# The place of the second pair of maxima in the slot order of the attentions

## The chip, the cores and the metric

The kernel runs on one core of a Trainium2 chip. The metric is the device time of one execution in microseconds.

## The reference, cut to what matters

Four layers run over x of 4 sequences x 512 tokens x 128. Three of them hold an attention with 16 heads of 8; the first is causal, the second has a linear bias, the third has one more key and query. The change touches these three alone.

```python
# layer 1, causal
scores = jnp.einsum('bhqd,bhkd->bhqk', q, k) * scale
scores = jnp.where(causal, jnp.asarray(-jnp.inf, scores.dtype), scores)
attn = jax.nn.softmax(scores, axis=-1)
out = jnp.einsum('bhqk,bhkd->bhqd', attn, v)
...
# layer 2
scores = jnp.einsum('bhtd,bhsd->bhts', q, k) * scale + bias[None]
w = jax.nn.softmax(scores, axis=-1)
y = jnp.einsum('bhts,bhsd->bhtd', w, v)
...
# layer 3
attn = jax.nn.softmax(dots / temperature, axis=-1)
out = jnp.einsum('bhij,bhjd->bhid', attn, v)[:, :, :n, :]
```

## The kernel before

An attention is cut into 16 units (a sequence and four heads), and a unit into 8 jobs (a tile of 128 rows and two of the four heads). Scores are computed twice: once with queries on the partitions, for the row maxima, which VectorE reduces, and once with keys on the partitions, for the exponentials, which ScalarE takes, and the value products, which TensorE accumulates. The negated maxima of a unit are transposed by TensorE ("turned") and go by DMA into the rows of the score operands, so maxima run 12 jobs ahead of scores. All engines walk the same slots t: TensorE issues the maxima of job t + 12, the scores of job t, in some odd slots a turned or an output product, and in every odd slot the value products of a tile (128 keys, four heads) whose exponentials belong to the two slots before. The PSUM banks 0 to 3 are a ring of two pairs, used in program order by maxima, turned and output products; banks 4 to 6 hold one score product each in turn, and a score product waits until the exponential of three products earlier has ended; bank 7 holds the values. In the causal attention the widths go from 128 to 512, in the others all are 512.

Of the kernel before, what the change touches and what calls it, by code (L numbers as in the profile page):

```python
# [136 lines left out]
def build_program(nc, args, out):  # L137
    ctx = ExitStack()
    with ctx:
# [3 lines left out]
        def sem(name):  # L143
            return ctx.enter_context(nc.semaphore(name))
# [27 lines left out]
        def bank(i):  # L172
            return PS[:, i, :]
# [116 lines left out]
        ring_filled, ring_free, scored, exped = (sem(n) for n in ("ring_filled", "ring_free", "scored", "exped"))  # L290
# [12 lines left out]
        def max_job(t):  # L303

            return t + LEAD if t + LEAD < JOBS else None

        def turned_unit(t):

            n = t + LEAD - 9
            return n // 8 if n >= 0 and n % 8 == 0 and n // 8 < UNITS else None  # L310

        def exp_job(t):
            return t if 0 <= t < JOBS else None

        def value_block(t):

            return t // 2 - 1 if t % 2 == 1 and 0 <= t // 2 - 1 < UNITS * CT else None

        def output_unit(t):
            return (t - 11) // 8 if t >= 11 and (t - 11) % 8 == 0 else None  # L320

        def slots():
            return range(-LEAD, JOBS + 4)

        ring_use, ring_freed, score_use = {}, [], {}
        uses_of_scores = freed = 0
        for a in range(3):
            for t in slots():  # L330
                job, turned, ex, done = max_job(t), turned_unit(t), exp_job(t), output_unit(t)
                if job is not None:
                    ring_use[a, "max", job] = len(ring_freed)
                    ring_freed.append((ring_free, freed + 1))
                    freed += 1
                if ex is not None:
                    score_use[a, ex] = uses_of_scores
                    uses_of_scores += 2
                if turned is not None:
                    ring_use[a, "turned", turned] = len(ring_freed)  # L340
                    freed += 1
                    ring_freed.append((ring_free, freed))
                if done is not None:
                    ring_use[a, "output", done] = len(ring_freed)
                    freed += 1
                    ring_freed.append((ring_free, freed))

# [165 lines left out]
        def tensor_program():  # L513
# [119 lines left out]
            def attention(a):  # L633
                o = ATT[a]
# [10 lines left out]
                def ring_banks(kind, n):  # L645
                    use = ring_use[a, kind, n]
                    if use >= 2:
                        pe.wait_ge(*ring_freed[use - 2])
                    return 2 * (use % 2)
# [21 lines left out]
                def turned(u):  # L671
                    b = ring_banks("turned", u)
                    pe.wait_ge(max_low, a * UNITS + u + 1)
                    pe.transpose(PS[0:32, b, 0:64].bitcast(BF16), nmp[:].rearrange("p i r q -> p (i r q)"), bf["ident"][:]
                                 ).then_inc(ring_filled, 1)
# [28 lines left out]
                def output(u):  # L704
                    b = ring_banks("output", u)
                    pe.wait_ge(evacuated, a * UNITS + u + 1)
                    for j in range(CT):
                        mm = pe.transpose(PS[:, b, j * P:(j + 1) * P], oT[:, j * P:(j + 1) * P], ident)
                    mm.then_inc(ring_filled, 1)

                for t in slots():
                    job, block = max_job(t), value_block(t)
                    if job is not None:
                        maxima(job)
                    if exp_job(t) is not None:
                        scores(t)
                    if turned_unit(t) is not None:
                        turned(turned_unit(t))
                    if output_unit(t) is not None:
                        output(output_unit(t))  # L720
                    if block is not None:
                        values(block)

# [181 lines left out]
            ternary_weights()  # L905
            layer0()
            attention(0)
            out_and_route1()
            routing1()
            shared_expert()  # L910
            experts1()
            combine_and_prep()
            attention(1)
            layer2_bias()
            layer2()
            attention(2)
            out_and_route3()
            gates3()
# [223 lines left out]
        def vector_program():  # L1142
# [160 lines left out]
            def attention(a):  # L1303
                o = ATT[a]

                def maxima(job):
                    u, qt, rp = job // 8, job % 8 // 2, job % 2
                    use, k = ring_use[a, "max", job], a * UNITS + u
                    nk = (qt + 1) * P if o["causal"] else S
                    if job % 8 == 0 and k >= 2:  # L1310
                        vec.wait_ge(max_low, k - 1)
                    vec.wait_ge(ring_filled, use + 1)
                    vec.tensor_reduce(negm[:, u % 2, 2 * rp:2 * rp + 2, qt], PS[:, 2 * (use % 2):2 * (use % 2) + 2, 0:nk],  # L1313
                                      AX.X, ALU.max, negate=True).then_inc(ring_free, 1)

                def void_maxima(u):
                    vec.wait_ge(*ring_freed[ring_use[a, "max", 8 * u + 7]])
                    vec.wait_ge(*V.at(u // G, "p3.vs"))
                    vec.scalar_tensor_tensor(negm[:, u % 2], void_score[:, u // G * CT:(u // G + 1) * CT, u % G * R:(u % G + 1) * R].rearrange("p q r -> p r q"),
                                             -1.0, negm[:, u % 2], ALU.mult, ALU.min).then_inc(void_low, 1)  # L1320

                def turned(u):
                    k, use = a * UNITS + u, ring_use[a, "turned", u]
                    if k >= NB:
                        vec.wait_ge(max_row[u % NB], 16 * (k // NB))
                    vec.wait_ge(ring_filled, use + 1)
                    vec.tensor_copy(mT[:, u % NB, :], PS[0:32, 2 * (use % 2), 0:64].bitcast(BF16)).then_inc(ring_free, 1)

                def output(u):
                    use = ring_use[a, "output", u]  # L1330
                    acc = bank(2 * (use % 2)).rearrange("p (x d) -> p x d", d=32)
                    if u > 0:
                        vec.wait_ge(*ring_freed[ring_use[a, "output", u - 1]])
                    elif a > 0:
                        vec.wait_ge(*ring_freed[ring_use[a - 1, "output", UNITS - 1]])
                    vec.wait_ge(ring_filled, use + 1)
                    if o["void"]:
                        vec.wait_ge(void_part, u + 1)
                        vec.tensor_tensor(total[:], acc[:, :, 0:HD + 1], void_add[:, u % 2].rearrange("p q r d -> p (q r) d"), ALU.add
                                          ).then_inc(void_added, 1)  # L1340
                        vec.wait_ge(void_added, u + 1)
                        acc = total
                    vec.reciprocal(rden[:].unsqueeze(2), acc[:, :, HD:HD + 1]).then_inc(inverted, 1)
                    vec.wait_ge(inverted, a * UNITS + u + 1)
                    vec.tensor_tensor(lanes[u // G].O[:, :, u % G * 32:u % G * 32 + 32].rearrange("p j (r d) -> p j r d", r=R),
                                      acc[:, :, 0:HD].rearrange("p (j r) d -> p j r d", r=R),
                                      rden[:].rearrange("p (j r) -> p j r", r=R).unsqueeze(3).broadcast_to([P, CT, R, HD]),
                                      ALU.mult).then_inc(ring_free, 1)

                for t in slots():  # L1350
                    if max_job(t) is not None:
                        maxima(max_job(t))
                        if o["void"] and max_job(t) % 8 == 7:
                            void_maxima(max_job(t) // 8)
                    if turned_unit(t) is not None:
                        turned(turned_unit(t))
                    if output_unit(t) is not None:
                        output(output_unit(t))

            def out_and_route1():  # L1360
                for beat, c in wave(4, 1):
# [456 lines left out]
        tensor_program()  # L1818
        scalar_program()
        vector_program()  # L1820
        gpsimd_program()

# [97 lines left out]
```

## Time and profile before

| | before |
|---|---|
| time, median of 3 runs | 1441.0 us (1439.8 to 1442.6) |
| the profiled execution: time | 1442.09 us |
| its span | 1440.8 us |
| TensorE busy | 1149.3 us (80%) |
| VectorE busy | 792.3 us (55%) |
| ScalarE busy | 642.9 us (45%) |
| GpSimd busy | 209.8 us (15%) |
| share of TensorE in the chain that ended last | 68% |
| L1313, maxima reduced on VectorE, 384 times | 404.8 us |
| L1008, exponentials on ScalarE, 768 times | 362.7 us |
| L686, score products on TensorE, 768 times | 234.1 us |
| L700, value products on TensorE, 1536 times | 185.8 us |
| L664, products for the maxima on TensorE, 768 times | 145.7 us |

Busy time is the sum over an engine's instructions, within the span of one profiled execution. The chain is followed back from the last instruction, at each step to what released it. Matmuls overlap, so the time from one start to the next says more than the length of one.

### The profile page before, as it was taken

The page shows a single profiled execution, that of the slowest core. Times are in us where ns is not written, and L with a number is a line of the kernel's source. Part 1 is how long each engine was busy: PE and PEld are TensorE (multiplying, and loading weights), DVE is VectorE, ACT ScalarE, POOL GpSimd, SP SyncE. Part 2 cuts the span into 40 slices and gives each one's busy share as a digit, 9 for nine tenths or more (in the row PEclk, how much of TensorE's full clock was granted, in tenths as well). Part 3 has the DMA queues.
Part 4 walks back from the last instruction along what each step waited for, and adds up shares of the span by engine and source line. Part 5 has one row for each costly group of instructions (what it writes and reads, how often), then busy time and mean ns, then how long its engine had stood idle before and what let it go on. Part 6 is the DMA issues. An engine that isn't in the chain of part 4 may idle for free.

```text
span 1440.8 us, 18254 instructions
## 1 busy us (share of the span) xinstructions
PE 1149.3 (80%) x6881; PEld 572.1 (40%) x6881; DVE 792.3 (55%) x1496; ACT 642.9 (45%) x1228; POOL 209.8 (15%) x360
## 2 busy tenths in 40 slices
PE   2798589998477990337999998968999963899994
PEld 1366334444454660112333335641222233455553
DVE  4975667674431012258888833377888824333334
ACT  2766336665123430113777764425777740221210
POOL 3225300000162007200000012100111121000001
PEclk9899879999688995566999999988999975799998
DMA  6301632223211202343222100362222020000001
GB/s 167 97 1 36 207 105 91 84 90 109 86 38 53 65 28 54 97 147 108 72 71 72 61 2 0 84 200 76 74 74 75 31 91 0 0 0 1 0 0 30
DMA packets 74415, 96.40 MB, mean 67 GB/s; under 512 B 9578, under 2 KB 55199, under 8 KB 73543
## 3 DMA queue, kind: packets, MB, share of 16 engines
q1 hardware_dynamic: 66934, 88.84, 19.4%
q0 software_dynamic: 2144, 3.76, 1.0%
q10 hardware_dynamic: 5248, 2.62, 0.6%
q8 instruction: 55, 0.90, 0.3%
q14 instruction: 34, 0.27, 0.1%
HBM read 68.08 MB, written 30.41 MB: 68 GB/s over the span
## 4 chain that ended last, share of the span: by engine, by line
PE 68%; DVE 15%; ACT 6%; POOL 5%; issue 4%; SPq 1%; DMA 1%; POOLq 0%; ACTq 0%; DVEq 0%
PE PS L520 14%; PE PS L686 12%; PE PS L700 11%; PE PS L664 7%; PE PS L525 5%; PE PS L901 4%; PE PS L802 3%; DVE negm L1313 3%; DVE X L1163 2%; POOL rs L1646 2%; PE PS L796 2%; PE PS L689 2%; POOL arena L1731 2%; PE PS L667 2%; PE PS L516 2%
## 5 line engine op out<-in xcount | busy, mean ns | idle before, releaser
L1313 DVE TENSOR_REDUCE negm<-PS 128x2 f32<-128x1024 f32 (+3 forms) x384 | 404.8, 1089 | 108.7 <-PE PS L664 61.6
L1008 ACT ACTIVATE arena<-PS 128x512 f32<-128x512 f32 (+3 forms) x768 | 362.7, 549 | 194.8 <-PE PS L689 121.9
L686 PE MATMUL PS<-arena 128*128 128x512 bf16 (+3 forms) x768 | 234.1, 364 | 13.5 <-ACT arena L1008 5.3
L700 PE MATMUL PS<-arena,VPAD 128*32 128x512 f32 (+3 forms) x1536 | 185.8, 554 | 0.1
L664 PE MATMUL PS<-arena 32*128 32x512 bf16 (+3 forms) x768 | 145.7, 382 | 29.3 <-DVE negm L1313 15.7
L664 PEld LDWEIGHTS PS<-arena 32*128 32x128 bf16 x768 | 36.6, 92 | 221.0 <-issue 92.1
L520 PE MATMUL PS<-arena,VPAD 128*128 128x512 f32 x256 | 121.6, 612 | 0.9 <-DVE arena L1607 0.8
L686 PEld LDWEIGHTS PS<-arena 128*128 128x128 bf16 x768 | 69.7, 98 | 123.0 <-issue 60.3
L520 PE MATMUL PS<-arena,W 128*128 128x512 f32 x200 | 108.0, 672 | 11.1 <-ACT arena L929 6.9
L925 ACT COPY arena<-PS 128x512 f32<-128x512 f32 x48 | 27.8, 583 | 173.2 <-PE PS L516 172.4
L1124 ACT ACTIVATE arena<-PS 128x512 f32<-128x512 f32 x64 | 38.2, 597 | 145.7 <-PE PS L520 145.7
L1614 DVE TENSOR_TENSOR arena<-PS,arena 128x512 f32<-128x512 f32 x64 | 44.3, 692 | 102.6 <-PE PS L520 91.3
L516 PE MATMUL PS<-c_ident,X 128*128 128x128 f32 x80 | 17.1, 352 | 101.8 <-DVE X L1163 101.8
L525 PE MATMUL PS<-W,arena 128*128 128x128 f32 x672 | 89.9, 294 | 8.0 <-DVE arena L1255 3.9
L525 PEld LDWEIGHTS PS<-W,arena 128*128 128x128 f32 x672 | 85.7, 208 | 22.1 <-ACT arena L936 10.9
L1776 POOL CAST nmp<-negm 128x16 bf16<-128x16 f32 x48 | 9.4, 196 | 545.9 <-DVE negm L1313 366.8
L1163 DVE TENSOR_SCALAR X<-arena,mv,rs 128x128 f32<-128x128 f32 x128 | 40.6, 381 | 67.4 <-POOL rs L1646 67.4
L1644 POOL TENSOR_SCALAR va<-mv 128x4 f32<-128x4 f32 x36 | 8.2, 227 | 449.3 <-DVE mv L1156 449.2
L901 PE MATMUL PS<-VPAD,arena 128*128 128x128 f32 x512 | 64.7, 280 | 0.8 <-DVE arena L1614 0.8
L520 PEld LDWEIGHTS PS<-arena,VPAD 128*128 128x128 f32 x256 | 46.5, 195 | 46.3 <-issue 43.9
L901 PEld LDWEIGHTS PS<-VPAD,arena 128*128 128x128 f32 x512 | 60.3, 192 | 11.5 <-issue 9.0
L520 PEld LDWEIGHTS PS<-arena,W 128*128 128x128 f32 x200 | 37.3, 211 | 59.0 <-ACT arena L929 27.9
(257 smaller groups left out, 1422.8 us busy)
## 6 DMA issues: line engine op xcount, KB each, us to landing
arena<-score_q SPq DMA_DIRECT2D x48, 288.0 KB
arena<-score_k SPq DMA_DIRECT2D x48, 288.0 KB
arena<-max_parts SPq DMA_DIRECT2D x48, 256.0 KB
max_parts<-arena SPq DMA_DIRECT2D x36, 256.0 KB
arena<-fixed_rows SPq DMA_DIRECT2D x6, 896.0 KB
score_k<-arena SPq DMA_DIRECT2D x36, 128.0 KB
score_q<-arena SPq DMA_DIRECT2D x12, 384.0 KB
slots_x<-zeros SPq DMA_DIRECT2D x1, 2560.0 KB, 11.6
```

Source lines behind the costliest of these rows:

```text
L516: t = pe.transpose(PS[:, b, j * P:(j + 1) * P], src[:, j, :], ident)
L520: pe.matmul(bank(b), w, x, start=True, stop=True).then_inc(*T.did(c, name))
L525: mm = pe.matmul(PS[:, b, j * D:(j + 1) * D], lhs(f, j), rhs(f), start=(f == 0), stop=(f == nf - 1))
L664: mm = pe.matmul(PS[:, b + i, 0:nk], MQ[s][rows, qt * P:(qt + 1) * P], MK[s][rows, 0:nk], start=True, stop=True)
L686: mm = pe.matmul(PS[:, b, q0:S], OK[s][:, r, kt * P:(kt + 1) * P], OQ[s][:, r, q0:S], start=True, stop=True)
L700: mm = pe.matmul(PS[32 * r:32 * r + 32, 7, q0:S], VP[:, u, kt, r, :], PB[:, kt % 2, r, q0:S], start=(kt == 0), stop=True, skip_group_check ...
L802: mm = pe.matmul(PS[:, L.A if j < 4 else L.B, j % 4 * D:j % 4 * D + D], L.eh[:, f, j * P:(j + 1) * P], W2E[:, e, f, :], start=(f == 0), st ...
L901: mm = pe.matmul(PS[:, L.B, j * D:(j + 1) * D], L.h2[:, f, j * P:(j + 1) * P], DN3[:, e, f, :], start=(e == 0 and f == 0 and j == 0), stop ...
L1008: act.activation(PB[:, kt % 2, r, q0:S], PS[:, 4 + use % 3, q0:S], ACT.Exp, scale=slope(u % G, r) if o["slope"] else 1.0).then_inc(exped, 1)
L1163: t = vec.tensor_scalar(dst[:, j, :], src[:, j, :], L.mv[:, j, 0:1], L.rs[:, j:j + 1], ALU.subtract, ALU.mult)
L1313: vec.tensor_reduce(negm[:, u % 2, 2 * rp:2 * rp + 2, qt], PS[:, 2 * (use % 2):2 * (use % 2) + 2, 0:nk], AX.X, ALU.max, negate=True).then_ ...
L1614: vec.tensor_tensor(L.h2[:, f, :], bank(L.A), L.gate[:, f, :], ALU.mult).then_inc(*V.did(c, f"e{e}.h{f}"))
```

## The change

In an odd slot the maxima of an odd job no longer stand first. They come behind the scores and the turned or output product, directly ahead of the value products, in TensorE's order; VectorE reduces them behind the turned copy or the output; and the ring of bank pairs is numbered in that order. Even slots are as they were.

```diff
--- before.py
+++ after.py
@@ -322,6 +322,13 @@
         def slots():
             return range(-LEAD, JOBS + 4)
 
+        def slot_uses(job, turned, done):
+
+            last = job is not None and job % 2 == 1
+            first = [("max", job)] if job is not None and not last else []
+            return (first + [("turned", turned)] * (turned is not None) + [("output", done)] * (done is not None)
+                    + [("max", job)] * last)
+
 
 
         ring_use, ring_freed, score_use = {}, [], {}
@@ -329,19 +336,11 @@
         for a in range(3):
             for t in slots():
                 job, turned, ex, done = max_job(t), turned_unit(t), exp_job(t), output_unit(t)
-                if job is not None:
-                    ring_use[a, "max", job] = len(ring_freed)
-                    ring_freed.append((ring_free, freed + 1))
-                    freed += 1
                 if ex is not None:
                     score_use[a, ex] = uses_of_scores
                     uses_of_scores += 2
-                if turned is not None:
-                    ring_use[a, "turned", turned] = len(ring_freed)
-                    freed += 1
-                    ring_freed.append((ring_free, freed))
-                if done is not None:
-                    ring_use[a, "output", done] = len(ring_freed)
+                for kind, n in slot_uses(job, turned, done):
+                    ring_use[a, kind, n] = len(ring_freed)
                     freed += 1
                     ring_freed.append((ring_free, freed))
 
@@ -710,7 +709,8 @@
 
                 for t in slots():
                     job, block = max_job(t), value_block(t)
-                    if job is not None:
+                    last = job is not None and job % 2 == 1
+                    if job is not None and not last:
                         maxima(job)
                     if exp_job(t) is not None:
                         scores(t)
@@ -718,6 +718,8 @@
                         turned(turned_unit(t))
                     if output_unit(t) is not None:
                         output(output_unit(t))
+                    if last:
+                        maxima(job)
                     if block is not None:
                         values(block)
 
@@ -1348,14 +1350,18 @@
                                       ALU.mult).then_inc(ring_free, 1)
 
                 for t in slots():
-                    if max_job(t) is not None:
-                        maxima(max_job(t))
-                        if o["void"] and max_job(t) % 8 == 7:
-                            void_maxima(max_job(t) // 8)
+                    job = max_job(t)
+                    last = job is not None and job % 2 == 1
+                    if job is not None and not last:
+                        maxima(job)
                     if turned_unit(t) is not None:
                         turned(turned_unit(t))
                     if output_unit(t) is not None:
                         output(output_unit(t))
+                    if last:
+                        maxima(job)
+                        if o["void"] and job % 8 == 7:
+                            void_maxima(job // 8)
 
             def out_and_route1():
                 for beat, c in wave(4, 1):
```

## Rows read from the trace of the kernel before

**Rows 1.** Windows: a steady slot pair of the third attention; busy us and instructions of each engine, clock.
```profile
1051.46:1054.24 2.78, 2.78 (x21) 0.66 (x18) 2.36 (x3) 2.07 (x5) 0.00 (x0) 1.00 0.35 113
```

**Rows 2.** Timeline of that pair: start, length, engine, line; idle before and releaser bracketed.
```profile
1052.27 2.06 ACT L1008 ACTIVATE arena<-PS 128x512 f32<-128x512 f32 x4 [0.71 <-PE PS L686]
1052.32 0.39 PE L664 MATMUL PS<-arena 32*128 32x512 bf16 x2
...
1052.64 0.67 PE L686 MATMUL PS<-arena 128*128 128x512 bf16 x2
1052.91 0.10 PEld L686 LDWEIGHTS PS<-arena 128*128 128x128 bf16 x1 [0.18 <-ACT arena L1008]
```

**Rows 3.** Timeline of a steady slot pair of the second attention.
```profile
725.62 2.06 ACT L1008 ACTIVATE arena<-PS 128x512 f32<-128x512 f32 x4 [0.89 <-PE PS L689]
...
726.33 0.38 PE L686 MATMUL PS<-arena 128*128 128x512 bf16 x1
```

**Rows 4.** TensorE's waits, third attention (950 to 1166 us): total, times, longest.
```profile
PE PS L664 <- DVE negm L1313: 7.1, 10, 1.4
```

## The prediction

> In a steady pair of slots of the third attention TensorE is busy all 2.78 us, VectorE 2.36 and ScalarE 2.07 [rows 1]: TensorE's own order sets the pace. The change adds and removes no work; it takes one pair of maxima (0.32 us from its first product to the next score product [rows 2]) out from between the score products.
>
> That pair now fills a wait. There are three score banks and four score products in a slot pair, so the fourth needs the first exponential to have ended. ScalarE starts at 1052.27 and takes 2.06/4 = 0.52 us each, so the first ends at 1052.79, and the fourth score product loads at 1052.91, already released by ScalarE [rows 2]. Its time hangs on the first score product alone, which doesn't move. So the fourth product stays where it is, TensorE idles ahead of it, and the maxima come behind it: the value products start 0.32 us later, 64 x 0.32 = 20 us. In the second attention the first exponential ends at 725.62 + 0.52 = 726.14, which frees the fourth product at about 726.26 against 726.33 now [rows 3]: 0.07 us comes back, 0.25 stays, 64 x 0.25 = 16 us. For the first attention, with smaller products of the same pattern, I estimate the same 16 us. Sum: 52 us.
>
> Against it stand TensorE's waits for maxima's banks, 7.1 us in the third attention [rows 4]. The new ring order puts the turned maxima or the output between the two maxima, which should remove some of that; but VectorE now gets a unit's last maxima later, behind the output, and the turned maxima may wait a few tenths of a us. I take off 4 us net. The value products wait for exponentials of the pair before, long done, so nothing is gained in front of them.
>
> The strongest way to no slowdown: if the fourth score product's bank came free in time, so that the maxima merely changed places, only the removed bank waits would be left, at most 7 us, 1434 us.
>
> I predict 1489 us, range 1470 to 1501; faster 0.03, within 0.2% 0.03, slower 0.94.

## The result

| | before | after |
|---|---|---|
| time, median of 8 runs each | 1441.3 us (1439.8 to 1445.4) | 1501.6 us (1500.1 to 1502.8) |
| ratio, 95% interval | | 1.0412 [1.040, 1.0424] |
| span of the profiled execution | 1440.8 us | 1499.2 us |
| first attention, first score product to last output product | 161.2 us | 182.4 us (+21.2) |
| second attention, the same | 198.1 us | 214.4 us (+16.3) |
| third attention, the same | 189.8 us | 210.8 us (+21.0) |
| score products on TensorE: idle before them, put down to the exponentials | 5.3 us | 47.6 us |

The change makes the kernel slower by 60 us (by 4.1%), 12 us more than forecast and 0.6 us beyond the upper end of the range. The three attentions lengthen by 58.5 us in the two traces, and the spans differ by 58.4, so nothing of note happens elsewhere.

The windows of the three attentions after the change (stretch, length, then busy us of TensorE, weight loads, VectorE, ScalarE, GpSimd; granted clock; DMA share; GB/s):

```profile
194.20:376.60 182.40, 167.77 (x1562) 75.00 (x1563) 105.12 (x160) 101.45 (x272) 6.22 (x30) 0.99 0.22 74
685.90:900.30 214.40, 199.47 (x1334) 63.52 (x1333) 151.85 (x162) 142.81 (x273) 11.15 (x34) 0.98 0.15 53
1018.50:1229.30 210.80, 185.98 (x1075) 49.38 (x1076) 156.48 (x190) 143.06 (x288) 24.15 (x80) 0.99 0.15 52
```

The granted clock in these stretches was 0.99, 0.98 and 0.98 before, and TensorE's instruction counts differ by one at most: neither a slower TensorE nor more work. In the third attention TensorE is busy 185.98 us, as before (186.00), in a stretch 21 us longer: what grew is idle time. In the first and the second its busy time grew as well, from 158.11 to 167.77 and from 195.44 to 199.47 us; the last section says why that is no added work.

Three groups of the page before (exponentials, score products, maxima), then the same three of the page after (busy us and mean ns of one, then idle time before them and what ended it):

```profile
L1008 ACT ACTIVATE arena<-PS 128x512 f32<-128x512 f32 (+3 forms) x768 | 362.7, 549 | 194.8 <-PE PS L689 121.9 <-PE PS L686 67.3
L686 PE MATMUL PS<-arena 128*128 128x512 bf16 (+3 forms) x768 | 234.1, 364 | 13.5 <-ACT arena L1008 5.3 <-issue 5.1 <-DMA arena<-mT 2.8
L664 PE MATMUL PS<-arena 32*128 32x512 bf16 (+3 forms) x768 | 145.7, 382 | 29.3 <-DVE negm L1313 15.7 <-DVE VPAD L1182 4.8 <-DVE VPAD L1184 4.2
...
L1010 ACT ACTIVATE arena<-PS 128x512 f32<-128x512 f32 (+3 forms) x768 | 359.2, 548 | 245.8 <-PE PS L688 158.2 <-PE PS L685 83.7
L685 PE MATMUL PS<-arena 128*128 128x512 bf16 (+3 forms) x768 | 230.1, 363 | 55.0 <-ACT arena L1010 47.6 <-issue 4.4 <-DMA arena<-mT 2.8
L663 PE MATMUL PS<-arena 32*128 32x512 bf16 (+3 forms) x768 | 144.4, 381 | 30.8 <-DVE negm L1315 17.1 <-DVE VPAD L1186 4.9 <-DVE VPAD L1184 4.8
```

ScalarE's exponentials are as long as they were (548 against 549 ns) and ScalarE waits more, not less; yet the score products now wait 47.6 us for it, where they waited 5.3. The maxima's waits for VectorE hardly changed (15.7 and 17.1 us).

A steady slot pair (an even slot and the odd slot behind it) of the third attention after the change, timeline; it answers to [rows 2]:

```profile
1097.60 0.09 PEld L663 LDWEIGHTS PS<-arena 32*128 32x128 bf16 x2 [0.84 <-issue]
...
1097.93 0.82 PE L685 MATMUL PS<-arena 128*128 128x512 bf16 x3
1098.41 2.07 ACT L1010 ACTIVATE arena<-PS 128x512 f32<-128x512 f32 x4 [1.03 <-PE PS L685]
1099.06 0.10 PEld L685 LDWEIGHTS PS<-arena 128*128 128x128 bf16 x1 [0.81 <-ACT arena L1010]
1099.07 0.39 PE L685 MATMUL PS<-arena 128*128 128x512 bf16 x1 [0.32 <-ACT arena L1010]
...
1099.39 0.39 PE L663 MATMUL PS<-arena 32*128 32x512 bf16 x2
1099.71 0.16 PEld L699 LDWEIGHTS PS<-arena,VPAD 128*32 128x32 f32 x8 [0.23 <-ACT arena L1010]
...
1100.70 0.09 PEld L663 LDWEIGHTS PS<-arena 32*128 32x128 bf16 x2 [0.84 <-issue]
```

Three score products run through (x3), 1097.93 to 1098.75. The fourth then stands until the first exponential (1098.41 + 0.52 = 1098.93) has given its bank back, and TensorE idles 0.32 us. It loads 1.46 us after the pair's first product; before, it did so after 1.45 us. The odd maxima, 0.32 us, come behind it, and the pair lasts 3.10 us instead of 2.78. The window of this pair, to be set beside [rows 1]:

```profile
1097.60:1100.70 3.10, 2.78 (x20) 0.65 (x16) 2.45 (x3) 2.07 (x4) 0.00 (x0) 1.00 0.45 128
```

TensorE's 2.78 us of work are still there, plus 0.32 us of nothing. The bank pair of the odd maxima had long been free (VectorE had begun to reduce their forerunners at 1096.72, for about 1.3 us, so until about 1098.0), but they didn't pass the stalled score product. The Trainium skill, "TensorE: Matmul & The Clock Gate", section "The mechanism", says the same of matmuls in general, that they keep a strict order and none is moved ahead of another; this trace agrees.

### The profile page after: what moved, and what is told of

The parts are those of the page before. It is cut to its first block, busy times and chain, and to the rows that moved or that the text cites. A ratio compares the mean times of both kernels' runs of the same rounds, so it can differ in the third digit from the quotient of the medians.

```text
span 1499.2 us, 18254 instructions
## 1 busy us (share of the span) xinstructions
PE 1161.6 (77%) x6881; PEld 573.8 (38%) x6881; DVE 800.6 (53%) x1496; ACT 641.7 (43%) x1228; POOL 209.0 (14%) x360
## 4 chain that ended last, share of the span: by engine, by line
PE 60%; DVE 16%; ACT 12%; issue 5%; POOL 5%; SPq 1%; DMA 1%; ACTq 0%; POOLq 0%; DVEq 0%
PE PS L519 14%; PE PS L699 10%; PE PS L685 8%; PE PS L663 7%; ACT arena L1010 6%; PE PS L524 5%; DVE negm L1315 4%; PE PS L903 4%; PE PS L804 3%; PE PS L798 2%; POOL rs L1652 2%; POOL arena L1737 2%; PE PS L666 2%; PE PS L515 2%; DVE X L1165 2%
## 5 line engine op out<-in xcount | busy, mean ns | idle before, releaser
L1315 DVE TENSOR_REDUCE negm<-PS 128x2 f32<-128x1024 f32 (+3 forms) x384 | 414.7, 1091 | 110.4 <-PE PS L663 51.1
L685 PE MATMUL PS<-arena 128*128 128x512 bf16 (+3 forms) x768 | 230.1, 363 | 55.0 <-ACT arena L1010 47.6
L663 PE MATMUL PS<-arena 32*128 32x512 bf16 (+3 forms) x768 | 144.4, 381 | 30.8 <-DVE negm L1315 17.1
L524 PE MATMUL PS<-W,arena 128*128 128x128 f32 x672 | 86.1, 286 | 8.7 <-DVE arena L1257 4.4
L524 PEld LDWEIGHTS PS<-W,arena 128*128 128x128 f32 x672 | 82.0, 200 | 22.6 <-ACT arena L938 10.9
L1165 DVE TENSOR_SCALAR X<-arena,mv,rs 128x128 f32<-128x128 f32 x128 | 37.5, 356 | 67.4 <-POOL rs L1652 67.4
```

What stands on the lines that cost most here:

```text
L524: mm = pe.matmul(PS[:, b, j * D:(j + 1) * D], lhs(f, j), rhs(f), start=(f == 0), stop=(f == nf - 1))
L663: mm = pe.matmul(PS[:, b + i, 0:nk], MQ[s][rows, qt * P:(qt + 1) * P], MK[s][rows, 0:nk], start=True, stop=True)
L685: mm = pe.matmul(PS[:, b, q0:S], OK[s][:, r, kt * P:(kt + 1) * P], OQ[s][:, r, q0:S], start=True, stop=True)
L1165: t = vec.tensor_scalar(dst[:, j, :], src[:, j, :], L.mv[:, j, 0:1], L.rs[:, j:j + 1], ALU.subtract, ALU.mult)
```

## The experiments

Theory: the fourth score product of a slot pair waits for a PSUM bank that the first exponential frees; the odd maxima used to fill that wait. Rival: maxima handed to VectorE later, or the new ring order, in which turned maxima and outputs come between the two maxima, cost the time.

### The first exponential at half width, in the changed kernel

```diff
-  act.activation(PB[:, kt % 2, r, q0:S], PS[:, 4 + use % 3, q0:S], ACT.Exp,
+  q1 = q0 + (S - q0) // 2 if rp == 0 and i == 0 else S
+  act.activation(PB[:, kt % 2, r, q0:q1], PS[:, 4 + use % 3, q0:q1], ACT.Exp,
```

> The changed kernel, with only the first of the four exponentials of a slot pair taken over half its columns (the other half of those weights is left out, so work is left out here). Main theory, that the fourth score product waits for this exponential and nothing stands in front of it any more: a 512-column exponential lasts 0.52 us and a 256-column one 0.30, so the wait shrinks by 0.2 us in the second and third attention and by 0.05 to 0.2 in the first, about 13 + 13 + 8 us; expected 1468 us (1460 to 1476). Rival, that the time comes from the new ring order and from maxima reaching VectorE later: neither is touched, so it stays at 1500 us.

Measured 1467.7 us, ratio to before 1.0174 [1.0151, 1.0197] (in the comparison that this run and the next three share, the kernel before took 1443.6 us). About 34 us of the 60 are gone. A group of its page, then its timeline in the third attention:

```profile
L685 PE MATMUL PS<-arena 128*128 128x512 bf16 (+3 forms) x768 | 229.4, 362 | 21.0 <-issue 4.9 <-ACT arena L1011 4.7 <-DMA arena<-mT 2.7
...
1055.90 1.31 PE L685 MATMUL PS<-arena 128*128 128x512 bf16 x4
...
1056.39 0.87 ACT L1011 ACTIVATE arena<-PS 128x256 f32<-128x256 f32 x2 [1.77 <-PE PS L685]
1056.82 0.10 PEld L685 LDWEIGHTS PS<-arena 128*128 128x128 bf16 x1 [0.60 <-ACT arena L1011]
```

The fourth product loads 0.92 us after the first score product started, not 1.13 as above: it moved by 0.21 us, about what the exponential lost (385 ns instead of 602 on average, by its trace). TensorE's idle time before the score products fell from 55.0 to 21.0 us, which is the 34 us. Neither the ring nor VectorE's order was touched, and the maxima still wait 17.7 us for VectorE, so the rival doesn't explain these 34 us.

### The same half exponential in the kernel before

The same edit.

> The kernel before, with the same first exponential of each slot pair taken over half its columns (work is left out as in the run beside it). Main theory: here the maxima fill the time, the fourth product waits 0.06 us at most, so no more than 4 to 5 us come off: expected 1437 us (1434 to 1441). If ScalarE's length itself set the pace in either kernel, this would gain as much as the changed kernel does, 30 us.

Measured 1436.7 us against 1443.6, ratio 0.9958 [0.9941, 0.9974]: 6 to 7 us, a little more than the 4 to 5 expected. The same shortening is worth 34 us where nothing stands before the fourth product, and 6 to 7 where the maxima do.

### The odd maxima between the third and the fourth score product

```diff
 # kernel before, TensorE, abridged; ring and VectorE as before
-maxima(odd job); scores(t)
+scores(t, between=odd job)
 ...
 for i in range(2):
+    if i == 1 and between is not None:
+        maxima(between)
     r, b = 2 * rp + i, score_bank(score_use[a, job] + i)
```

> The kernel before, with the odd maxima of a slot pair moved behind its third score product and ahead of its fourth. Main theory: the maxima again stand in front of the fourth product and fill the wait for its bank; expected 1441 us (1435 to 1447). Rival, that maxima handed to VectorE later cost the time by themselves: they come 0.27 us later of the 0.9 us that the change moves them, so about a third of the 60 us, 1459 us.

Measured 1443.7 us against 1443.6 for the kernel before in the same comparison, ratio 0.9996 [0.9979, 1.0014]. Its timeline, third attention:

```profile
1052.83 0.39 PE L664 MATMUL PS<-arena 32*128 32x512 bf16 x2
...
1053.15 0.82 PE L688 MATMUL PS<-arena 128*128 128x512 bf16 x3
...
1053.90 0.09 PEld L664 LDWEIGHTS PS<-arena 32*128 32x128 bf16 x2 [0.42 <-issue]
...
1054.29 0.10 PEld L688 LDWEIGHTS PS<-arena 128*128 128x128 bf16 x1 [0.29 <-ACT arena L1011]
...
1055.61 0.39 PE L664 MATMUL PS<-arena 32*128 32x512 bf16 x2
```

Three score products go first, as in the changed kernel, and the maxima stand 0.21 us later than before (1.07 against 0.86 us into the pair); the pair lasts 2.78 us again. The fourth product loads 1.46 us into the pair (1054.29), as in the changed kernel, but with the maxima ahead of it. From the changed kernel this one differs in the ring and in VectorE's order as well; the last run below shares both with this one and has the maxima behind the fourth product.

### The new ring and VectorE order alone

```diff
 # changed kernel, TensorE, order of an odd slot, abridged
-scores(t); turned; output; maxima(odd job); values
+turned; output; maxima(odd job); scores(t); values
```

> The changed kernel with its ring order and VectorE order kept (turned maxima and output ahead of the odd maxima), but in TensorE's order the odd maxima again ahead of the third score product; the turned or output product stands ahead of them. Main theory: the fourth product's wait is filled again, and what is left is the 0.15 us that a product for maxima needs behind the turned one, 45 times: expected 1446 us (1438 to 1453). Rival, that the new ring and VectorE order cost the time: 1490 us or more.

Measured 1478.4 us, ratio 1.0242 [1.0219, 1.0266]: both expectations miss, mine by 32 us. The trace shows why, in the third attention:

```profile
1081.84 0.39 PE L663 MATMUL PS<-arena 32*128 32x512 bf16 x2
...
1082.70 0.39 PE L663 MATMUL PS<-arena 32*128 32x512 bf16 x2
...
1084.62 0.39 PE L663 MATMUL PS<-arena 32*128 32x512 bf16 x2
...
1088.19 0.39 PE L663 MATMUL PS<-arena 32*128 32x512 bf16 x2
...
1089.83 0.20 DVE L1334 COPY mT<-PS 32x128 bf16<-32x128 bf16 x1
...
1089.97 0.39 PE L663 MATMUL PS<-arena 32*128 32x512 bf16 x2 [0.57 <-DVE negm L1320]
```

Pairs without a turned or output product last 2.78 us (1081.84 to 1084.62), so the ring order costs nothing there. In the others the odd maxima now use the banks that the pair's even maxima have just filled, and TensorE waits 0.57 us (turned) or 0.22 us (output) for VectorE to reduce those. That is a wait this edit itself makes: in the changed kernel two more score products stand in between. So this run doesn't say what the changed order of the turned and output products costs there; the next one does.

### The odd maxima behind the scores, but ahead of the turned and output products

```diff
 # kernel before, TensorE, order of an odd slot, abridged; ring and VectorE as before
-maxima(odd job); scores(t); turned; output; values
+scores(t); maxima(odd job); turned; output; values
```

> The kernel before (its ring order and VectorE order too), with the odd maxima of a slot pair moved in TensorE's order behind all four score products, but still ahead of the turned or output product. Main theory: the wait for the fourth bank stands unfilled as in the changed kernel, so nearly the whole loss is there. Of the rest, the 0.15 us behind a turned product (45 times, 7 us) and the third attention's 3.5 us of waits for VectorE go, and the next even maxima wait about 0.4 us in the turned slots of the second and third attention for the odd maxima's banks (30 times, 12 us): expected 1504 us (1497 to 1511). Rival, that the turned and output products ahead of the odd maxima cost what they cost in the run with the ring order alone (35 us): 1470 us.

Measured 1506.0 us, ratio 1.045 [1.0413, 1.0486]. Two groups of its page:

```profile
L686 PE MATMUL PS<-arena 128*128 128x512 bf16 (+3 forms) x768 | 229.7, 363 | 55.0 <-ACT arena L1011 47.5 <-issue 4.5 <-DMA arena<-mT 2.7
...
L664 PE MATMUL PS<-arena 32*128 32x512 bf16 (+3 forms) x768 | 144.0, 380 | 37.0 <-DVE negm L1316 24.3 <-DVE VPAD L1185 4.7 <-DVE VPAD L1187 4.0
```

With the old ring and VectorE order the whole loss is there, with 47.5 us of waits for exponentials (47.6 in the changed kernel). From the kernel with the maxima between the third and the fourth score product (1443.7 us), this one differs in TensorE's order alone. The maxima wait 24.3 us for VectorE here and 17.1 us in the changed kernel. The intervals of the two ratios meet (1.0413 to 1.0486, and 1.040 to 1.0424): putting the turned and output products ahead is worth nothing, or a few us, and doesn't cause the loss.

## Why the prediction was right on the cause and short on the size

**The main cause.** TensorE's order sets the pace, and one pair of products for the maxima was moved out of a wait that it had filled. A slot pair (an even slot and the odd slot behind it) has four score products but three score banks; the fourth needs the first exponential to have ended. In the third attention it loads about 1.46 us into the pair whatever stands before it. With the maxima in front TensorE had work up to then (pair 2.78 us); with the maxima behind it idles 0.32 us and does them afterwards (3.10 us). Score products' waits for exponentials rose from 5.3 to 47.6 us, and the kernel from 1441.3 to 1501.6 us. With the maxima put between the third and the fourth score product, and all else as before, the kernel took 1443.7 us beside 1443.6; with the maxima behind all four, and all else as before, 1506.0 us beside 1440.7. With the first exponential of each pair taken over half its columns (the other half left out), the changed kernel took 1467.7 us, 34 less, and the old one 1436.7 beside 1443.6, only 6 to 7 less. One run settles nothing: with the changed kernel's ring and VectorE order, but the turned or output product and the odd maxima put ahead of the third score product, it took 1478.4 us, as that order makes waits of its own, 0.57 us before the maxima of a pair with a turned product.

**The step that said that the fourth score product stays where it is and that the value products start later, by 0.32 us in the third attention and 0.25 in the second: right.** Steady pairs went from 2.78 to 3.10 and from 2.94 to 3.21 us (+0.32, +0.27). A steady pair of the second attention, before (two lines) and after:

```profile
724.76 0.39 PE L664 MATMUL PS<-arena 32*128 32x512 bf16 x2
...
727.70 0.39 PE L664 MATMUL PS<-arena 32*128 32x512 bf16 x2
...
764.18 0.39 PE L663 MATMUL PS<-arena 32*128 32x512 bf16 x2
...
767.39 0.39 PE L663 MATMUL PS<-arena 32*128 32x512 bf16 x2
```

The kernel before had shown the bare wait: the maxima run 12 jobs ahead of the scores, so at the end of each attention six slot pairs have no maxima left to issue. There, its timeline reads

```profile
1151.92 0.82 PE L686 MATMUL PS<-arena 128*128 128x512 bf16 x3
...
1153.06 0.39 PE L686 MATMUL PS<-arena 128*128 128x512 bf16 x1 [0.32 <-ACT arena L1008]
```

which is the pattern of the changed kernel, 0.32 us included.

**Counting 64 slot pairs per attention: too many.** Those same six pairs have no maxima to move, so 58 count. With the measured 0.32 and 0.27 us a pair that is 18.6 us in the third attention and 15.7 in the second, where 20 and 16 had been put.

**The estimate that the first attention, with its smaller products, would lose the same 16 us as the second: mis-sized, it was 21.2 us.** The causal maxima have mask products as well, which move with them. Narrow as it is, a pair of 128-column maxima with its masks delays the value products by 0.37 us (306.55 to 306.92 us after the change), more than a 512-column pair without masks does:

```profile
306.55 0.23 PE L663 MATMUL PS<-arena 32*128 32x128 bf16 x2
...
306.92 0.16 PEld L699 LDWEIGHTS PS<-arena,VPAD 128*32 128x32 f32 x8
```

A unit of four slot pairs went from 10.03 to 11.56 us, +0.38 us a pair on average.

**Taking off 4 us net, because the new ring order would remove waits for the maxima's banks: wrong.** The 7.1 us (10 waits) of such waits were read from a window that began at 950 us. The first score product of that attention comes at 979.7 us, and all ten lie ahead of it, none behind: they belong to the lead-in, in which the maxima run alone, ahead of the first scores, and TensorE waits for VectorE. The lead-in of the changed kernel has 6.4 us of them, and behind it 3.5 us of new ones came (next point). There was nothing to take off.

**The remark that the turned maxima might wait a few tenths of a us: the place was right, the wait was another, and it had no term of its own in the sum.** Turned maxima are those that TensorE transposes, once in eight jobs. Slot pairs with such a product grew more than the rest. In the third attention such a pair went from 2.91 to 3.62 us, +0.71 instead of +0.32:

```profile
1092.70 0.22 PE L673 MATMUL PS<-b_ident,nmp 128*32 128x128 bf16 x1
...
1093.19 0.39 PE L663 MATMUL PS<-arena 32*128 32x512 bf16 x2 [0.27 <-DVE negm L1315]
```

It is the odd maxima that wait there, 0.27 us, for the even ones to be reduced, since VectorE is late from the output of the slot pair before. Thirteen such waits make the 3.5 us. The turned product in front of them costs another 0.26 us (from the fourth score product to these maxima it is 0.85 us, 1092.34 to 1093.19, instead of the 0.32 of a steady pair). In return a wait of 0.13 us for VectorE, which the same pair had ahead of the next even maxima in the kernel before, is gone (there 1.13 us lie between the value products and those maxima, 1059.32 to 1060.45, instead of 1.00).

In the second attention the turned pair grew by 0.41 us against 0.27 elsewhere (2.96 to 3.37), with no wait for VectorE: 0.14 us is the product alone. Such pairs come 15 times per attention, so they make about 0.39 x 15 = 6 us in the third and 0.14 x 15 = 2 us in the second. With 18.6 and 15.7 us that is 24.5 and 17.8; measured were 21.0 and 16.3.

Two things make up the difference. The 13 pairs with an output grew by only 0.24 us in the third attention, 1 us less in all. And the first two pairs of an attention did not grow at all: in the third they went from 7.55 and 4.70 us to 6.71 and 4.06, in the second from 3.93 and 5.07 to 3.93 and 4.29, which against the growth counted for them is 2.1 and 1.3 us less. That gives 21.4 and 16.5 us. In these pairs TensorE's granted clock was still low in both kernels (0.50, which is 1.2 GHz, in the first pair, and 0.52 to 0.63 in the second). And no value products stand yet between the odd maxima and the next even ones, so after the change the two follow each other directly and run side by side. Before, at 982.23, and after, at 1020.39:

```profile
982.23 0.61 PE L664 MATMUL PS<-arena 32*128 32x512 bf16 x2
...
1020.39 0.61 PE L663 MATMUL PS<-arena 32*128 32x512 bf16 x4
```

Four products take the 0.61 us of two. How much of the 2.1 and 1.3 us comes from this and how much from the clock, which rose a little earlier in the second pair after the change, was not separated.

**The remark that the value products wait for exponentials long done, so that nothing is gained in front of them: right.** TensorE idled 0.1 us in all before its 1536 value products, in both kernels; there was no wait there for the maxima to fill.

The sum on record, 16 + 16 + 20 - 4 = 48 us, stands against 21 + 16 + 21 = 58 in the trace: 5 us too little for the first attention, 4 taken off without cause, 1 in the third. That the second and the third attention came out within 1 us is partly luck: too many pairs, and first pairs that lost nothing, made up for the turned ones that had no price.

## What to carry to other kernels

In an in-order engine, ask of each instruction not what it costs but what wait it stands in front of. The work directly ahead of an instruction that waits is free as long as it fits the wait, and the same work one place later is paid in full; here that was 0.32 us, 58 times in the third attention. With n buffers in rotation, look at product n + 1 of each burst. Here the maxima did as well between the third and the fourth product as ahead of the third (1443.7 and 1443.6 us). And look for a stretch of the same loop in which the filler is missing (a tail, a lead-in): it shows the bare wait before anything is changed. A window for a steady state must begin where the steady state does: 7.1 us of waits were counted that lay ahead of it. The Trainium skill, "Trainium Kernel Development and Optimization", section "Best Practices", says that consistent bubbles can mean that SBUF or PSUM ran out; here the bubble of 0.32 us in each slot pair is a fourth product with three banks.

## What was unexpected in the hardware

A turned product (a transpose with a 32-column weight, 128x128 bf16) ahead of value products cost TensorE next to nothing: in the second attention of the kernel before the two start 0.01 us apart (723.74 and 723.75 us), and a pair with a turned product lasts 2.96 us, beside 2.94 without. Ahead of the products for the maxima it takes 0.16 us. The kernel before, then the changed one:

```profile
723.74 0.23 PE L674 MATMUL PS<-b_ident,nmp 128*32 128x128 bf16 x1
723.75 0.17 PEld L700 LDWEIGHTS PS<-arena,VPAD 128*32 128x32 f32 x8
...
762.70 0.23 PE L673 MATMUL PS<-b_ident,nmp 128*32 128x128 bf16 x1
...
762.86 0.39 PE L663 MATMUL PS<-arena 32*128 32x512 bf16 x2
```

The turned and the value products have weights of 32 columns (128*32), the maxima of 128 (32*128). That this is the reason is a guess; no run tested it.

Busy time can also grow without work: in the first attention TensorE is busy 167.8 us instead of 158.1, with one instruction more in the count. Added up without regard to overlap, the lengths of its products there are 506 us in both traces. Products that used to overlap their neighbours now stand alone, so a rise in busy time is no proof of slower instructions.
